# Retention: queries used without their decay, and the root of a tile's variances by Newton steps on VectorE

### Which function is being tuned?

```python
q = _rotary(x @ Wq.T); k = _rotary(x @ Wk.T); v = x @ Wv.T; g = x @ Wg.T   # by heads
scores = jnp.einsum('bhtd,bhsd->bhts', q, k) * D ** (-0.5) * decay[None]     # decay: gamma_h ** (t - s), causal
o = jnp.einsum('bhts,bhsv->bhtv', scores, v).transpose(0, 2, 1, 3)
mean = jnp.mean(o, axis=-1, keepdims=True)
var = jnp.var(o, axis=-1, keepdims=True)
o = (o - mean) * jax.lax.rsqrt(var + EPS)          # EPS = 1e-5, one group for each token and head
o = o * gn_weight + gn_bias
return jnp.einsum('btc,oc->bto', o * silu(g), Wo)
```

### Which lines change?

Queries are transposed as rotated, with no decay of their row; GpSimd's sum of the query halves and its scaling are gone, and VectorE adds queries and keys in one operation of 1024 columns. An output row is then scaled by a factor of its row and head, so the epsilon of the group norm is divided by the square of that factor (geps). GpSimd keeps the scaling of the keys (kd) and the decay of the state. The root of the variances moves to VectorE, directly behind the sum of squares and ahead of the rotation, by three Newton steps from an integer seed.

```diff
-    c["c_gq"] = (gamma[None, :] ** (i[:, None] + 1) * RD ** -0.5).astype(f)
+    c["c_geps"] = (1e-5 / (gamma[slots][None, :] ** (i[:, None] + 1) * RD ** -0.5) ** 2).astype(f)
...
-        def group_root(pool, link, i):
-            g_ = nc.gpsimd
-            pool.wait_ge(var_summed, i + 1)
-            link(g_.tensor_scalar(gvar, gvar, 1.0 / RV, 1e-5, ALU.mult, ALU.add))
-            ready(pool, o_normed, i)
-            root_of(g_, link, grs, gvar, gnt[:, 0, :]).then_inc(o_rstd, 1)
+        def group_root(dve, link, i):
+            v_ = nc.vector
+            dve.wait_ge(var_summed, i + 1)
+            link(v_.scalar_tensor_tensor(out=gvar, in0=gvar, scalar=1.0 / RV, in1=geps, op0=ALU.mult, op1=ALU.add))
+            ready(dve, o_normed, i)
+            rsqrt(v_, link, grs, gvar, gnt[:, 0, :]).then_inc(o_rstd, 1)
...
 (TensorE)
-                    pe.wait_ge(rot_ready, n + 1)
+                    pe.wait_ge(rotated_qk, n + 1)
...
-                        nc.tensor.transpose(bank(6)[:, p4 * P:(p4 + 1) * P], qd[n % 2][:, p4 * P:(p4 + 1) * P], ident)
+                        nc.tensor.transpose(bank(6)[:, p4 * P:(p4 + 1) * P], rot[n % 2][:, p4 * P:(p4 + 1) * P], ident)
...
+                        ready(pe, kd_made, n)
...
 (VectorE)
                     sum_squares(dve, n - 1)
+                    group_root(dve, link, n - 1)
...
-                    v_.tensor_tensor(rot[(n + 1) % 2][:, 512:1024], rc[:, 512:1024], rs[:, 512:1024],
-                                     ALU.add).then_inc(k_rotated, 1)
+                    ready(dve, kd_made, n - 1)
+                    v_.tensor_tensor(rot[(n + 1) % 2], rc, rs, ALU.add).then_inc(rotated_qk, 1)
...
 (GpSimd)
-                if n >= 1:
-                    group_root(pool, link, n - 1)
...
-                    link(g_.tensor_tensor(rot[m % 2][:, 0:512], rc[:, 0:512], rs[:, 0:512], ALU.add))
-                    ins = g_.tensor_tensor(heads(qd[m % 2]), heads(rot[m % 2][:, 0:512]), spread(gq, RH, RD), ALU.mult)
...
+                    pool.wait_ge(rotated_qk, m + 1)
+                    ready(pool, delta_done, m - 1)
+                    g_.tensor_tensor(heads(kd[m % 2]), heads(rot[m % 2][:, 512:1024]), spread(gk, RH, RD),
+                                     ALU.mult).then_inc(kd_made, 1)
```

More of the change, by code:

```diff
@@ L267, in build @@
         rcos, rsin = A.tile(NT, RD // 2), A.tile(NT, RD // 2)
-        gq, gk = A.tile(RH), A.tile(RH)
+        geps, gk = A.tile(RH), A.tile(RH)
         stacks_at = A.at
@@ L273, in build @@
         outputs_at = A.at
-        qd = [A.tile(RH * RD) for _ in range(2)]
         kd = [A.tile(RH * RD) for _ in range(2)]
@@ L365, in build @@
         xT_done, xT_copied = sem("xT_done"), sem("xT_copied")
-        qk_done, rot_muls, rot_ready = sem("qk_done"), sem("rot_muls"), sem("rot_ready")
-        k_rotated, k_first, idle_ready = sem("k_rotated"), sem("k_first"), sem("idle_ready")
+        qk_done, rot_muls, kd_made = sem("qk_done"), sem("rot_muls"), sem("kd_made")
+        rotated_qk, k_first, idle_ready = sem("rotated_qk"), sem("k_first"), sem("idle_ready")
         v_done, v_copied = sem("v_done"), sem("v_copied")
@@ L411, in rsqrt, with root_of @@
             return ins
-        def root_of(eng, link, y, v, tmp):
+        def root_of(eng, link, y, v, tmp, scale=1.0):
             link(eng.tensor_tensor(y, v, epst[:, 1:2].to_broadcast(list(v.shape)), ALU.pow))
@@ L417, in root_of @@
             link(eng.tensor_tensor(tmp, tmp, v, ALU.mult))
-            link(eng.tensor_scalar(tmp, tmp, -0.5, 1.5, ALU.mult, ALU.add))
+            link(eng.tensor_scalar(tmp, tmp, -0.5 * scale, 1.5 * scale, ALU.mult, ALU.add))
             return eng.tensor_tensor(y, y, tmp, ALU.mult)
@@ L630, in _ @@
             sp.dma_start(rsin, d["c_rsin"]).then_inc(load["qk"], 16)
-            sp.dma_start(gq, d["c_gq"]).then_inc(load["qk"], 16)
+            sp.dma_start(geps, d["c_geps"]).then_inc(load["qk"], 16)
             sp.dma_start(gk, d["c_gk"]).then_inc(load["qk"], 16)
@@ L717, in _ @@
                     project_qk(1)
-                    pe.wait_ge(k_rotated, 1)
                 if this:
-                    pe.wait_ge(rot_ready, n + 1)
+                    pe.wait_ge(rotated_qk, n + 1)
                     ready(pe, use_emptied, sum(at <= (n - 1, 1) for at in USES))
@@ L816, in _ @@
                     sum_squares(dve, n - 1)
+                    group_root(dve, link, n - 1)
                 if n + 1 < NTILE:
                     dve.wait_ge(qk_done, n + 2)
-                    ready(dve, rot_ready, n + 1)
                     c = (n + 1) % NT
@@ L833, in _ @@
                     ready(dve, qkT_done, n)
-                    v_.tensor_tensor(rot[(n + 1) % 2][:, 512:1024], rc[:, 512:1024], rs[:, 512:1024],
-                                     ALU.add).then_inc(k_rotated, 1)
+                    ready(dve, kd_made, n - 1)
+                    v_.tensor_tensor(rot[(n + 1) % 2], rc, rs, ALU.add).then_inc(rotated_qk, 1)
                 if n == -1:
-                    dve.wait_ge(k_rotated, 1)
+                    dve.wait_ge(rotated_qk, 1)
                     v_.tensor_tensor(heads(kd[0]), heads(rot[0][:, 512:1024]), spread(gk, RH, RD), ALU.mult) \
@@ L911, in _ @@
                     ready(pool, state_ready, n)
+                    ready(pool, state_dec, n)
                     if n % NT:
@@ L924, in _ @@
                         latents_rooted(link, m).then_inc(lat_rooted, 1)
-                if n + 1 < NTILE:
+                if 1 <= n + 1 < NTILE:
                     m = n + 1
-                    pool.wait_ge(rot_muls, m + 1)
-                    ready(pool, qkT_done, m - 1)
-                    link(g_.tensor_tensor(rot[m % 2][:, 0:512], rc[:, 0:512], rs[:, 0:512], ALU.add))
-                    ins = g_.tensor_tensor(heads(qd[m % 2]), heads(rot[m % 2][:, 0:512]), spread(gq, RH, RD), ALU.mult)
[L932 to L936, removed]
+                    pool.wait_ge(rotated_qk, m + 1)
+                    ready(pool, delta_done, m - 1)
+                    g_.tensor_tensor(heads(kd[m % 2]), heads(rot[m % 2][:, 512:1024]), spread(gk, RH, RD),
+                                     ALU.mult).then_inc(kd_made, 1)
                 for m in range(2):
@@ L1360, in _ @@
                 store_parts(0, 0)
-                sp.wait_ge(k_rotated, NTILE)
-                sp.wait_ge(rot_ready, NTILE)
+                sp.wait_ge(rotated_qk, NTILE)
+                sp.wait_ge(kd_made, NTILE - 1)
                 sp.wait_ge(qkT_done, NTILE)
@@ L1412, in _ @@
                 for kind, k in order():
-                    if kind == "D16a":
-                        group_root(pool, link, k)
-                    elif kind in ("q_rot", "k_rot"):
+                    if kind in ("q_rot", "k_rot"):
                         w = "qk".index(kind[0])
@@ L1840, in _ @@
                             act.wait_ge(sc_masked, NTILE)
-                            act.wait_ge(rot_ready, NTILE)
+                            act.wait_ge(rotated_qk, NTILE)
+                            act.wait_ge(kd_made, NTILE - 1)
                             act.wait_ge(state_dec, NTILE)
@@ L2012, in _ @@
                         sum_squares(dve, k)
+                        group_root(dve, link, k)
                     elif kind == "D16b":
```

### What does the profiler show before the change?

How to read it: one execution, slowest core, us unless ns; L and a number is a source line. 1 busy time by engine, 2 the same in 40 slices (tenths; PEclk the granted TensorE clock), 3 DMA queues, 4 the chain that set the end, 5 groups by cost and what they waited for, 6 DMA issues and landing times.

```text
span 968.7 us, 22981 instructions
## 1 busy us (share of the span) xinstructions
PE 869.9 (90%) x9127; PEld 443.3 (46%) x9127; DVE 757.2 (78%) x1156; ACT 654.7 (68%) x1285; POOL 394.6 (41%) x607
## 2 busy tenths in 40 slices
PE   7999899999787988998898689889989999999985
PEld 5777778687532443444573322336322222222233
DVE  5675766867677788888668698876989999999855
ACT  2556465756525877786556568765778888999972
POOL 3765757787532552225455112433441112111340
PEclk9999999999999999999999999999999999999998
DMA  9000000100501044111420620033106000100000
GB/s 311 1 2 1 1 2 1 64 15 1 157 1 43 23 135 145 41 41 51 138 78 2 192 57 27 13 111 97 48 8 203 22 21 21 40 2 2 6 23 23
DMA packets 49598, 52.53 MB, mean 54 GB/s; under 512 B 9066, under 2 KB 40810, under 8 KB 49332
## 3 DMA queue, kind: packets, MB, share of 16 engines
q1 hardware_dynamic: 45204, 48.12, 16.5%
q0 software_dynamic: 4288, 2.94, 1.1%
HBM read 32.37 MB, written 19.68 MB: 54 GB/s over the span
## 4 chain that ended last, share of the span: by engine, by line
PE 30%; DVE 14%; ACT 5%; issue 3%; POOL 2%; DMA 2%; SPq 0%; DVEq 0%; ACTq 0%; POOLq 0%
DVE arena L2035 10%; PE banks L1697 10%; PE banks L1662 7%; PE banks L1582 4%; ACT arena L1855 3%; PE banks L1772 2%; PE banks L1780 2%; PE banks L1793 1%; PE banks L1705 1%; POOL sorted_rows L1465 1%; PE banks L1720 1%; DMA arena<-arena 1%; ACT arena L1868 1%; DMA arena<-sorted_rows 0%; PE banks L1816 0%
## 5 line engine op out<-in xcount | busy, mean ns | idle before, releaser
L2035 DVE TENSOR_REDUCE arena<-banks 128x2 f32<-128x1024 f32 (+1 forms) x384 | 440.2, 1196 | 48.0 <-PE banks L1582 25.8
L1855 ACT ACTIVATE arena<-banks 128x512 f32<-128x512 f32 (+1 forms) x768 | 409.7, 588 | 84.9 <-PE banks L1662 61.2
L1697 PE MATMUL banks<-arena 128*9 128x256 f32 (+1 forms) x3328 | 247.6, 376 | 5.8 <-ACT arena L1868 3.9
L1662 PE MATMUL banks<-arena 61*128 61x512 bf16 (+4 forms) x896 | 163.9, 366 | 22.1 <-ACT arena L1855 10.7
L1582 PE MATMUL banks<-arena 56*128 56x512 bf16 (+3 forms) x896 | 160.5, 361 | 25.6 <-DVE arena L2035 21.6
L1662 PEld LDWEIGHTS banks<-arena 61*128 61x128 bf16 (+1 forms) x896 | 43.9, 93 | 179.1 <-ACT arena L1855 147.5
L1438 POOL CAST arena<-arena 16x128 bf16<-16x128 f32 x32 | 9.0, 280 | 284.7 <-ACT arena L1923 280.9
L1697 PEld LDWEIGHTS banks<-arena 128*9 128x9 f32 x3328 | 52.9, 89 | 127.2 <-issue 76.8
L1582 PEld LDWEIGHTS banks<-arena 56*128 56x128 bf16 x896 | 44.9, 94 | 50.8 <-DVE arena L2035 42.5
L415 POOL TENSOR_TENSOR arena<-arena 128x8 f32<-128x8 f32 (+1 forms) x35 | 51.3, 1466 | 29.9 <-DVE arena L2199 27.5
L1448 POOL DMA_DIRECT2D arena<-arena x96 | 55.1, 578 | 10.7 <-POOL arena L1441 9.2
(11 more groups left out here) (243 smaller groups left out, 1433.4 us busy)
## 6 DMA issues: line engine op xcount, KB each, us to landing
arena<-k_products SPq DMA_DIRECT2D x32, 224.0 KB
arena<-q_products SPq DMA_DIRECT2D x64, 112.0 KB
arena<-e_w SPq DMA_DIRECT2D x22, 256.0 KB, 3.3
q_products<-arena SPq DMA_DIRECT2D x12, 384.0 KB, 3.3
k_products<-arena SPq DMA_DIRECT2D x12, 384.0 KB, 3.8
arena<-arena POOLq DMA_DIRECT2D x96, 4.0 KB, 1.8
sorted_rows<-c_pads SPq DMA_DIRECT2D x2, 709.5 KB, 8.7
q_products<-arena SPq DMA_DIRECT2D x4, 288.0 KB, 4.1
```

The lines of the kernel that those rows point to most:

```text
L1662: ins = nc.tensor.matmul(bank(S_BANK + (use + par) % SCORES)[:, at:at + C - o], Ks[n % NS][rows, y, kt * P:(kt + 1) * P], Qs[n % NS][rows, ...
L1697: ins = nc.tensor.matmul(PS[h * VROWS:h * VROWS + VW, AV_BANK, o:end], V[:, b, kt, HG * g + h, :], Pr[u % PROBS][:, h, o:end], start=(kt = ...
L1855: s_.activation(Pr[s % PROBS][:, 2 * x + par, o:C], scores[:, o:C], ACT.Exp) \
L2035: v_.tensor_reduce(of[:, :, x], two_banks[:, :, 0:width], AX.X, ALU.max).then_inc(ring_dve, 1)
```

### How fast was the old version?

| what | before |
|---|---|
| time, median of three runs | 969.55 us (969.52 to 975.1) |
| the profiled execution | 970.33 us, span 968.7 us |
| TensorE busy, whole span | 869.9 us (90%) |
| VectorE busy, whole span | 757.2 us (78%) |
| GpSimd busy, whole span | 394.6 us (41%) |
| TensorE busy from 60 to 80 us, in retention | 19.98 of 20 us, granted clock 1.00 |
| TensorE busy from 100 to 120 us | 17.25 of 20 us, granted clock 1.00 |
| VectorE busy from 60 to 80 us | 11.07 of 20 us |

### What was predicted before the run?

TensorE was taken to set a plain tile's period, about 14 us, with VectorE's ring close behind. A loss of 15 us over 15 tiles, less 3.5 and 1 to 2 us, left some 11 us net: 980 us, range 972 to 987 us.

### What happened to the run time?

The kernel now needs 1.5% more time.

| what | before | after |
|---|---|---|
| time, median | 972.82 us (10 runs, 968.72 to 975.43) | 986.94 us (9 runs, 984.75 to 990.52) |
| ratio | | 1.0148, 95% interval 1.0126 to 1.0171 |
| the profiled execution, its span | 970.33 us, 968.7 us | 987.09 us, 985.5 us |
| TensorE busy | 869.9 us | 880.1 us |
| VectorE busy | 757.2 us | 790.2 us |

The kernel became slower by 1.5%. GpSimd lost 97 us of work and VectorE gained 33 us. The profiled execution before, 970.33 us, lies 2.5 us under the median of its ten runs, and that of the changed kernel at its median, so the profiled spans differ by 16.8 us where the medians differ by 14.1 us. Where the 16.8 us were lost is read from the mask of the scores, which VectorE does once for each of the 16 tiles.

What follows compares the result with a forecast made beforehand.

Steps and rivals of the forecast that it cites:

- The ring of a plain tile: VectorE's chain from output sum to mask: 2.7 us added against 1.9 us of slack, so 0.8 to 1.0 us lost.
- The sum over the tiles: Retention, 15 tiles: the longer chain through VectorE costs 15 us in all.
- A tile in which VectorE also works for the next layer: Slack partly spent already by work such as other roots, so up to 2.7 us show.
- those hidden by other products of TensorE: Tiles in which extra products of TensorE hide the time added on VectorE.
- What comes back: Gains set against the loss: 3.5 us of TensorE waits, and 1 to 2 us from sooner starts.
- the waits for GpSimd: TensorE waited 3.5 us in all for GpSimd between rotation and transposes; the change removes GpSimd from that path.
- a sooner first tile and sooner loads: First tile and the loads that follow the last rotation start some microseconds sooner, giving 1 to 2 us.
- the net of some 11 us: Whole kernel: the loss of 15 us over 15 tiles less what the change gives back.
- The strongest other way: Next layer's products hide the longer ring in most tiles, sooner loads advance attention; near 967 us; within 1% had 0.38.

### Why was the prediction right in its direction and too small?

**What the main cause is.** VectorE's root stands in a ring of dependent work that was already within 2 us of TensorE's own pace. With the root put back on GpSimd, and all else as changed, the kernel took 973.6 us against 973.79 us before (ratio 1.0002, 0.9979 to 1.0025). With two of the three Newton steps left out it took 973.35 us (ratio 0.9994, 0.9974 to 1.0014). So the loss of 1.5% appears only with the root on VectorE at its full length. The wider sum of queries and keys costs nothing by itself, as those two runs still have it; but behind the full root its 0.53 us stands in the ring too, so it is part of the 0.94 us that a plain tile lost. The one stretch at half clock, 2.2 of the 17.4 us, is absent from both runs (granted 1.00 from 20 to 240 us).

**The ring of a plain tile: right.** I had said that at most 1.9 us were free, that root and wider sum take 2.7 us, and that 0.8 to 1.0 us show in a plain tile. The root took 2.12 us, its step behind the sum of squares about 0.1 us, the wider sum 0.53 us more, and a plain tile went from 14.05 to 14.99 us, 0.94 us more.

**The sum over the tiles: nearly right.** I put 15 us over 15 tiles. The stretch from first mask to last grew by 236.6 - 219.2 = 17.4 us in the profiled execution, of which 2.2 us belong to a stretch at half clock that I had not forecast. A tile in which VectorE also works for the next layer was to pay up to 2.7 us; from mask to mask the most was 2.76 us, in the first tile, which has no such work, and 2.4 us in a later one. Two tiles paid 0.2 to 0.3 us, as those hidden by other products of TensorE were to do.

**What comes back: this step failed.** I took 4 to 5 us off: 3.5 us for the waits for GpSimd, and 1 to 2 us for a sooner first tile and sooner loads. The waits did vanish, and gave nothing. With the root back on GpSimd and the queries' part alone they were gone too, and the time stayed (ratio 1.0002): where TensorE had stood 1.79 and 1.73 us for GpSimd, it now stood 1.52 and 1.47 us a little later in the same tiles, for ScalarE's copy of the transposed queries and keys. A wait that is named last hides the next bound behind it, and I had counted it as if nothing stood there. The first tile didn't start sooner either: its transposes began at 15.65 us before and 15.74 us after, and its mask at 19.61 and 19.71 us. Behind retention 0.7 us came back; whether that came from sooner loads no run shows.

So the net of some 11 us should have been the gross of 15 us and no more; measured was 1.48% of 972.82 us, 14.4 us. That the two come so close is in part luck, as the stretch at half clock was not in my sum. The predicted 980 us stood on 969.55 us, the median then known, and so meant 10.4 us; it was too low by that term, and the 986.94 us lie at the very top of the range of 972 to 987 us.

**The strongest other way.** It took the next layer's products to hide the longer ring in most tiles. In the changed kernel 15 of TensorE's 16 tiles show a wait for the mask ahead of the product with the values, 7.5 us in all, and 7.7 us more go to waits for the rotation. The next layer also brings VectorE work where it brings TensorE none: in the tile from 96.8 us VectorE first takes a root and a scaling of the next layer (97.64 to 100.93 us), TensorE has no product of that layer, and it waits 2.36 us for the rotation.

### What carries over to other kernels?

Before work is moved to an engine with idle time, follow the ring that it would stand in, from one tile's output to the next tile's: VectorE was busy for 78% of the span, yet of 2.7 us added only 1.9 us were free. A chain of tiny dependent operations costs its count, 0.2 us each here, more than its size. Don't count a removed wait as a gain until it is known what the engine waits for next; here it was another engine's copy, in the same tile.

### What did the runs show that I had not expected?

- Who starts first decides who pays between VectorE and GpSimd. The same gating operation of 128x1024 took 1.23 us when GpSimd's sum began 0.1 us behind it and 2.29 us when that sum began 0.57 us ahead; an operation of 128x8 went from 0.17 to 1.11 us. With only the root moved off GpSimd, GpSimd's next work started earlier and hit VectorE's path: of the 1.49 us that a plain tile lost against before, 1.08 us came this way, although GpSimd did less.
- The two halves of the change are not additive: the queries' part alone took 0.0% more time, the move of the root alone 2.7%, both together 1.5%.
- A wait of 2.36 us of TensorE stood ahead of a stretch at half clock (granted 0.51 from 108 to 115 us) which cost 2.2 us. The length of the wait alone doesn't tell: with only the root moved, TensorE waited 2.36 us ahead of the same product in the same tile and the clock stayed at 1.00 (100 to 120 us); later in that run one wait of 2.88 us was followed by no stretch at half clock and another was. What decides it stays open.
